# Attention's small products moved among the twelve slots of a batch, with x and oT double-buffered

**Profile.** One profiled execution on the slowest core, in us unless ns is written; L12 is line 12 of the kernel. 1 busy time (PEld: TensorE's weight loads), 2 busy tenths in 40 slices (PEclk: granted clock), 3 DMA queues, 4 the chain that ended last, 5 costly groups with the idle time before them and its releaser, 6 DMA issues.

```text
span 682.9 us, 15559 instructions
## 1 busy us (share of the span) xinstructions
PE 578.1 (85%) x4578; PEld 464.2 (68%) x4578; DVE 451.6 (66%) x1808; ACT 408.6 (60%) x1290; POOL 215.5 (32%) x149
## 2 busy tenths in 40 slices
PE   2346688998997999999999999999746999999996
PEld 1114466676775767667767767767526699999995
DVE  6694779789889797797897797565645443333322
ACT  3661475868767587687787787787833443333320
POOL 6567746776777777730000000000000000000001
PEclk9997898999999899999999999999986999999999
DMA  1734666566566555641221221212182000000001
GB/s 29 165 41 76 106 157 104 77 104 113 81 106 103 77 101 92 108 93 38 58 55 44 60 53 45 64 49 51 38 318 92 4 21 23 23 23 23 23 23 28
DMA packets 89348, 49.22 MB, mean 72 GB/s; under 512 B 60092, under 2 KB 88396, under 8 KB 89048
## 3 DMA queue, kind: packets, MB, share of 16 engines
q1 hardware_dynamic: 70616, 36.01, 19.8%
q0 software_dynamic: 18688, 12.67, 14.7%
HBM read 32.98 MB, written 15.58 MB: 71 GB/s over the span
## 4 chain that ended last, share of the span: by engine, by line
PE 60%; DVE 16%; ACT 12%; issue 7%; DMA 2%; SPq 2%; DVEq 0%; ACTq 0%
PE psum L1115 12%; PE psum L1273 10%; PE psum L1283 9%; ACT prob L537 5%; PE psum L1136 5%; PE psum L1181 5%; PE psum L1238 5%; PE psum L1106 5%; PE psum L1168 3%; DVE prob L833 2%; PE psum L1243 2%; ACT late L546 2%; DVE shared L715 1%; ACT r_sb L562 1%; PE psum L1123 1%
## 5 line engine op out<-in xcount | busy, mean ns | idle before, releaser
L537 ACT ACTIVATE prob<-prob,smin 128x256 f32<-128x256 f32 x384 | 192.5, 515 | 0.4 <-DVE smin L833 0.4
L833 DVE CUSTOM_DVE_ANT_0 prob<-psum,near 128x256 f32<-128x256 f32 x384 | 142.3, 419 | 44.9 <-PE psum L1106 33.9
L1136 PE MATMUL psum<-ident,prob 128*128 128x128 f32 x768 | 118.5, 278 | 22.7 <-ACT late L546 16.4
L1136 PEld LDWEIGHTS psum<-ident,prob 128*128 128x128 f32 x768 | 90.1, 142 | 41.3 <-ACT prob L537 12.7
L546 ACT ACTIVATE late<-psum 128x512 f32<-128x512 f32 x128 | 76.4, 597 | 17.4 <-PE psum L1136 17.4
L537 ACT ACTIVATION_READ_ACCUMULATOR prob<-prob,smin 128x1 f32 x384 | 80.1, 209 | 0.0
L488 POOL DMA_DIRECT2D by_row<-shared x2 | 1.1, 576 | 249.1 <-DVEq L1013 249.1
L670 ACT ACTIVATE late<-psum 128x512 f32<-128x512 f32 x48 | 28.7, 597 | 77.6 <-PE psum L1273 77.6
L1283 PE MATMUL psum<-shared,late 128*128 128x192 f32 x384 | 65.3, 327 | 0.0
L1283 PEld LDWEIGHTS psum<-shared,late 128*128 128x128 f32 x384 | 62.0, 190 | 0.7 <-issue 0.7
L1115 PE MATMUL psum<-xT,wk 128*128 128x256 f32 x192 | 50.1, 399 | 12.0 <-ACT kT L570 12.0
(11 more groups left out here) (161 smaller groups left out, 1028.0 us busy)
## 6 DMA issues: line engine op xcount, KB each, us to landing
rel_terms<-r_sb SPq DMA_DIRECT2D x48, 252.0 KB, 2.3
near<-rel_terms SPq DMA_DIRECT2D x384, 24.0 KB
near<-in_win SPq DMA_DIRECT2D x1, 3840.0 KB, 12.9
wout<-in_wout SPq DMA_DIRECT2D x1, 2880.0 KB, 10.2
out_y<-h SPq DMA_DIRECT2D x16, 96.0 KB
out_y<-h SPq DMA_DIRECT2D x16, 91.5 KB
shared<-in_w SPq DMA_DIRECT2D x1, 768.0 KB, 5.9
shared<-in_w SPq DMA_DIRECT2D x1, 576.0 KB, 8.0
```

What stands on the lines that cost most here:

```text
L537: ins = act.activation(prob[:, m, c, :], prob[:, m, c, :], ACT.Exp, bias=smin[:, m, c:c + 1], scale=-1.0, accum_out=rsum[:, g, c, hg:hg + 1])
L833: last = dve.tensor_tensor_reduce(prob[:, m, c, :], psum[:, S0 + hg, c * T:(c + 1) * T], rel[:, g, c, hg, REL_AT[c]:REL_AT[c] + T], 1.0, B ...
L1136: last = nc.tensor.transpose(psum[:, T0 + k % 2, t * T + c * P:t * T + (c + 1) * P], prob[:, k % RING, c, t * P:(t + 1) * P], ident[:, :])
```

**Timings so far.**

| | before |
|---|---|
| time, median of 3 runs | 685.66 us (685.19 to 685.98) |
| the profiled execution: time / span | 684.72 / 682.9 us |
| busy over the span: PE, PEld, DVE, ACT, POOL | 85%, 68%, 66%, 60%, 32% |
| chain that ended last, by engine | PE 60%, DVE 16%, ACT 12%, issue 7% |
| 330 to 380 us (steady attention): PE, DVE, ACT busy of 50.00 us | 46.74, 40.09, 39.35 |
| 180 to 230 us (attention beside gathers and embedding): the same | 42.27, 42.64, 35.56 |
| 560 to 683 us (feed-forward): the same of 123.00 us | 117.19, 38.46, 35.46 |

**Reference program.**

```python
h = embeddings(...)                      # 16 x 256 x 192
x = layernorm(h)
qkv = x @ qkv_w.T + qkv_b                # 12 heads of 16
attn_scores = einsum('bhtd,bhsd->bhts', q, k)
rel_emb = rel_pos_emb[clip(s - t, -16, 16) + 16]
rel_scores = einsum('bhtd,tsd->bhts', q, rel_emb)
attn = softmax((attn_scores + rel_scores) * 16 ** -0.5)
out = einsum('bhts,bhsd->bhtd', attn, v)
h = h + out @ out_w.T + out_b
h = h + feed_forward(layernorm(h))
```

**Patch.** Twelve heads are evicted by the two engines in a new dealing: VectorE takes slots 1, 5, 8, 9 where it took 1, 3, 7, 11. The transposed x (xTs) and the attention output (oT) get two buffers. The products move as follows (TensorE's slot and bank):

| product | before | after |
|---|---|---|
| terms of group 0 | slot 1, after the last P.V output, UB | slot 1, ahead of it, UB |
| q2, k0 | slot 2, UB | slot 2, UB |
| k1, k2 ("k12") | slot 3, UB | slot 3, WB |
| v | slot 3, WB | slot 10, UB |
| terms of group 1 | slot 6, UB | slot 4, UB |
| output projection of the sequence before | slot 4, UB | slot 6, UB |
| q0, q1 of the sequence after the next ("q01") | slot 11, UB | slot 11, WB |

ScalarE's copies of terms go to slots 1, 5, 9 (before 1, 6, 8) and stand ahead of its copies of o; the kT copies and VectorE's reads move along.

```diff
-DVE_SLOTS = (1, 3, 7, 11)
+DVE_SLOTS = (1, 5, 8, 9)
...
-        xT = sb("xT", [P, 2, T])
+        xTs = sb("xTs", [P, 2, 2, T])
+        xT = xTs[:, 0, :, :]
...
-            oT = sb_b("oT", [P, GRP, T])
+            oT = sb_b("oT", [P, 2, GRP, T])
...
-        R_SLOTS = (1, 6, 8)
+        R_SLOTS = (1, 5, 9)
...
-        NORM_ODD = {1: (0,), 3: (1,), 4: (2,), 8: (3,), 9: (4,)}
+        NORM_ODD, NORM_EVEN = {3: (0,), 4: (1,), 8: (2,), 11: (3,)}, {0: (4,), 1: (5,), 3: (6,), 4: (7,)}
...
-                if before and k == 1:
-                    outputs(b - 1, GRP - 1)
-                if now and k in (5, 9):
-                    outputs(b, k // 4 - 1)
                 if ahead and k in R_SLOTS:
                     u, g = b + 1, R_SLOTS.index(k)
                     act.wait_ge(s["r_psum"], u * GRP + g + 1)
@@ -563,27 +561,33 @@
                                    near_t[:, :, TERMS - 1:TERMS]
                                    .to_broadcast([P, TC * HG, right]), ACT.Copy)\
                         .then_inc(s["r_ready"], 1)
-                if ahead and k == 2:
+                if before and k == 1:
+                    outputs(b - 1, GRP - 1)
+                if now and k in (5, 9):
+                    outputs(b, k // 4 - 1)
+                if ahead and k == 3:
                     u = b + 1
 
                     act.wait_ge(s["q_ready"], (u + 1) * 2)
                     act.activation(kT[:, 1 - r, 0, :], psum[:, UB, T:2 * T], ACT.Copy)\
                         .then_inc(s["k_ready"], 1)
-                if ahead and k == 3:
+                if ahead and k == 4:
                     u = b + 1
                     act.wait_ge(s["qk_psum"], (u + 1) * 3)
                     act.activation(kT[:, 1 - r, 1:GRP, :].rearrange("p g t -> p (g t)"),
-                                   psum[:, UB, :], ACT.Copy).then_inc(s["k_ready"], 1)
+                                   psum[:, WB, :], ACT.Copy).then_inc(s["k_ready"], 1)
+                if ahead and k == 10:
+                    u = b + 1
                     act.wait_ge(s["v_psum"], u + 1)
                     act.activation(v1[:, 1 - r, :, :, 0:HD],
-                                   psum[:, WB, 0:TC * D]
+                                   psum[:, UB, 0:TC * D]
                                    .rearrange("p (c h d) -> p c h d", c=TC, d=HD), ACT.Copy)\
                         .then_inc(s["v_ready"], 1)
                 if ahead2 and k == 7:
                     u = b + 2
                     act.wait_ge(s["xT_psum"], u + 1)
-                    act.activation(xT[:, 0, :], psum[:, WB, 0:T], ACT.Copy)
-                    act.activation(xT[0:LAST, 1, :], psum[0:LAST, WB, T:2 * T], ACT.Copy)\
+                    act.activation(xTs[:, r, 0, :], psum[:, WB, 0:T], ACT.Copy)
+                    act.activation(xTs[0:LAST, r, 1, :], psum[0:LAST, WB, T:2 * T], ACT.Copy)\
                         .then_inc(s["xT_ready"], 1)
...
-                                      psum[:, UB, :].rearrange("p (g t) -> p g t", g=2),
+                                      psum[:, WB, :].rearrange("p (g t) -> p g t", g=2),
                                       q_mask[:, None, :].to_broadcast([P, 2, T]), ALU.mult)\
                         .then_inc(s["q_ready"], 1)
-                if ahead and k == 2:
-                    u = b + 1
-                    dve.wait_ge(s["qk_psum"], u * 3 + 2)
-                    dve.tensor_tensor(qT[:, 1 - r, 2, :], psum[:, UB, 0:T], q_mask[:, :],
-                                      ALU.mult).then_inc(s["q_ready"], 1)
                 if before and k == 2:
-                    outputs(b - 1, GRP - 1)
+                    outputs(b - 1, 1 - r, GRP - 1)
                 if now and k in (6, 10):
-                    outputs(b, k // 4 - 1)
+                    outputs(b, r, k // 4 - 1)
                 if now and k in (2, 6, 10):
 
                     g = k // 4
@@ -874,9 +873,14 @@
                     dve.tensor_copy(rinvs[:, :, :, :],
                                     rinv[:, :, :, None].to_broadcast([P, TC, HG, ROW])).then_inc(
                         s["inverse"], 1)
-                if ahead2 and k == 4:
+                if ahead and k == 2:
+                    u = b + 1
+                    dve.wait_ge(s["qk_psum"], u * 3 + 2)
+                    dve.tensor_tensor(qT[:, 1 - r, 2, :], psum[:, UB, 0:T], q_mask[:, :],
+                                      ALU.mult).then_inc(s["q_ready"], 1)
+                if ahead2 and k == 5:
                     xn_rows(b + 2)
-                if before and k == 5:
+                if before and k == 7:
                     u = b - 1
                     dve.wait_ge(s["out_psum"], u + 1)
                     rows = h[:, bass.ds(u * TC, TC), :]
@@ -889,12 +893,12 @@
                 if k % HG == 0:
                     sums(b, k, now, ahead)
 
-            def outputs(b, g):
+            def outputs(b, r, g):
 
                 dve.wait_ge(s["o_ready"], b * GRP + g + 1)
 
-                wait(dve, s["out_psum"], b)
-                dve.tensor_tensor(oT[:, g, :], o_sb[:, :], psum[:, WB, T:2 * T], ALU.mult)\
+                wait(dve, s["out_psum"], b - 1)
+                dve.tensor_tensor(oT[:, r, g, :], o_sb[:, :], psum[:, WB, T:2 * T], ALU.mult)\
                     .then_inc(s["oT_ready"], 1)
...
-            def projected(column, w, at):
+            def projected(bank, column, w, at, ru):
 
                 for t in range(2):
-                    last = mm(psum[:, UB, column * T:(column + 1) * T],
-                              w[:, t, at * P:(at + 1) * P], xT[:, t, :],
+                    last = mm(psum[:, bank, column * T:(column + 1) * T],
+                              w[:, t, at * P:(at + 1) * P], xTs[:, ru, t, :],
                               start=t == 0, stop=t == 1)
                 return last
 
@@ -1141,52 +1145,42 @@
                     scores(b, r, k // HG + 1)
                 if k == 8 and ahead:
                     scores(b + 1, 1 - r, 0)
+                if ahead and k == 1:
+
+                    pe.wait_ge(s["q_ready"], (b + 1) * 2 + 1)
+
+                    if now:
+                        pe.wait_ge(s["v_ready"], b + 1)
+                    terms(b + 1, 1 - r, 0)
                 if before and k == 1:
 
                     pe.wait_ge(s["oT_ready"], b * GRP - 1)
                     outputs(b - 1, 1 - r, GRP - 1)
-                if ahead and k == 1:
-
-                    pe.wait_ge(s["q_ready"], (b + 1) * 2 + 1)
-                    terms(b + 1, 1 - r, 0)
                 if ahead and k == 2:
                     u = b + 1
 
                     pe.wait_ge(s["r_ready"], u * GRP + 1)
-                    projected(0, wq, 2)
-                    projected(1, wk, 0).then_inc(s["qk_psum"], 1)
+                    projected(UB, 0, wq, 2, 1 - r)
+                    projected(UB, 1, wk, 0, 1 - r).then_inc(s["qk_psum"], 1)
                 if ahead and k == 3:
                     u = b + 1
 
-                    pe.wait_ge(s["k_ready"], u * 2 + 1)
-                    projected(0, wk, 1)
-                    projected(1, wk, 2).then_inc(s["qk_psum"], 1)
                     if before:
                         pe.wait_ge(s["oT_ready"], b * GRP)
-                    for c in range(TC):
-                        for t in range(2):
-                            last = mm(psum[:, WB, c * D:(c + 1) * D], xT[:, t, c * P:(c + 1) * P],
-                                      wv[:, t, :], start=t == 0, stop=t == 1)
-                    last.then_inc(s["v_psum"], 1)
-                if before and k == 4:
-                    u = b - 1
-                    pe.wait_ge(s["oT_ready"], (u + 1) * GRP)
-
-                    pe.wait_ge(s["k_ready"], 2 * (min(b + 2, B) if isinstance(b, int) else b + 2))
-                    if not ahead:
-                        pe.wait_ge(s["r_ready"], B * GRP)
-                        wait(pe, s["h2_ready"], u)
-                    for c in range(TC):
-                        for g in range(GRP):
-                            last = mm(psum[:, UB, c * D:(c + 1) * D],
-                                      oT[:, g, c * P:(c + 1) * P], wo[:, g, :],
-                                      start=g == 0, stop=g == GRP - 1)
-                    last.then_inc(s["out_psum"], 1)
+                    projected(WB, 0, wk, 1, 1 - r)
+                    projected(WB, 1, wk, 2, 1 - r).then_inc(s["qk_psum"], 1)
+                if ahead and k == 4:
+                    u = b + 1
+
+                    pe.wait_ge(s["q_ready"], u * 2 + 2)
+                    pe.wait_ge(s["k_ready"], u * 2 + 1)
+                    terms(u, 1 - r, 1)
                 if now and k in (5, 9):
 
                     g = k // 4 - 1
                     if g == 0 and ahead:
-                        pe.wait_ge(s["v_ready"], b + 2)
+                        pe.wait_ge(s["v_ready"], b + 1)
+                        pe.wait_ge(s["k_ready"], b * 2 + 4)
                     elif g == 0:
```

(62 more changed lines are left out.)

**Forecast.** TensorE was taken to bound the kernel between 75 and 500 us. Waits removed, 21 us (11.0 nearly whole, 2, about 8), against 10 us of new waits: 685.7 - 21 + 10 = 674.7, rounded to 675 us, range 664 to 686.

**Effect.** Run time went down by 4.0%.

The changed kernel takes 659.24 us (median; 654.59 to 661.99) against 685.82 us (685.19 to 686.85) for the kernel before: a ratio of 0.9604, 95% interval 0.9546 to 0.9662. That is 26.6 us less. The profiled execution is the fastest of these: 654.59 us, span 652.8, against 684.72 and 682.9.

What follows compares the result with a forecast made beforehand.

Steps and rivals of the forecast that it cites:

- What bounds the attention phase: Between 75 and 500 us TensorE carries the kernel, standing still 1.62 us of a 25.93 us steady body, its work unchanged.
- k12 in the other bank ends the wait for the k0 copy: First k column: k12's matmuls no longer wait for the k0 copy; the 11.0 us go nearly whole.
- Terms ahead of o give back half of 4.1 us: Before the third q column: terms issued and copied ahead of o give back about half of 4.1, 2 us.
- The eviction's wait falls by 8 of 16.4 us: Before slot 11: VectorE's slot 9 eviction and v in slot 10 take the 0.67 wait in ten or more bodies.
- New waits at the shared bank of P.V, 0.6 us a body, 10 us in all: k12, q01 and x transposes share P.V's bank; VectorE evicts slots 8 and 9: 0.6 us a body, 10 in all.
- The way to slower: Bank's round trip at slots 3, 5, 11, VectorE copies delaying 10, 11: 24 us against 21, 689 us; slower 0.15.

**Why the prediction was wrong in size.**

The prediction was 675 us (664 to 686), faster; measured were 659.24 us. The direction was right and the waits named did end, but the size was not: 10.7 us forecast, 26.6 measured.

- **What bounds the attention phase.** TensorE, whose only idle time in a steady body of before is four stops for ScalarE's copies, 1.62 us of 25.93. This held. Matmuls are as many after as before, and the steady body fell to 24.10 us in the mean (24.85 and 23.34 in turn).
- **The step that failed: a stop was priced at the idle named beside it, and the eviction's term was half of what it should be.** The sum took 21 us of ScalarE's waits away and gave back 10, 11 net. Measured, these waits fell by 29.2 us (11.0 for the k0 copy, 3.3 for copied terms, 14.9 for evictions), all other waits rose by 10.5, and the net is 18.7 us, from 43.1 in 77 stops to 24.4 in 29. The rest had no term: each stop also loses the overlap of two groups of matmuls, and the next group takes longer, 0.22 to 0.27 us a stop in the steady body of before (0.97 us for four), 0.17 in a body beside the gathers. For 48 stops fewer that is 8 to 12 us, an estimate; with the 18.7 it makes 27 to 31, of the 30.1 by which the profiled pair differs. With k12 alone put back into the shared bank, one stop of 1.23 us cost 0.24 us more than its idle. With the order of o (P.V's output) and terms alone put back, three stops with 1.24 us of named idle made a body 2.04 us longer.
- **k12 in the other bank ends the wait for the k0 copy.** Right: 11.0 us went to nothing. Put back alone, the kernel took 676.6 us. The Trainium skill ("Perfetto Trace Analysis", section "Matmuls") advises that independent groups of matmuls rotate through PSUM banks so that the copy out of one overlaps the next group; the trace agrees, with 0.75 us gained at this one place in each body.
- **Terms ahead of o give back half of 4.1 us.** Too small in the sum: it was 3.3 us. And the order is worth far more than that in the new arrangement, since the three copies of terms now share slots with the three copies of o. Put back alone, the kernel took 676.5 us.
- **The eviction's wait falls by 8 of 16.4 us.** It fell by 14.9, the largest miss among the named waits. The term counted the 0.67 us stop alone and not in every body; the 0.18 us stop at slot 8 went too. The output projection now stands between the transposes of slots 6 and 7, which gives ScalarE time to finish; that is read from the trace, as no run moved that product alone. For the 0.67 the reason given was half right. Of "slot 9's eviction goes to VectorE and v fills slot 10", v is enough: with the old dealing alone put back the wait at slot 11 stayed away. The dealing alone in the kernel before took the stop away in one body of two, put a stop of 1.75 us for VectorE in its place in the other, and made the kernel 0.7% slower.
- **New waits at the shared bank of P.V, 0.6 us a body, 10 us in all.** The size was right, 10.5 us over the phase. Not every body has them: in the steady loop 0.45 us for the attention output in that bank and 0.55 for q, 1.00 in every second body, 1.52 with restarts; beside the gathers 1.17 us for the attention output in several bodies. Of the two bodies of the loop the one that stops is the one where VectorE also works on the embedding's statistics ahead of its evictions, and without the embedding (420.85 to 444.18 us) it does not stop. So the bank's round trip alone is not what stops TensorE there, and that the size came out is in part luck.
- **The way to slower** would have needed 0.5 us at three places in every body. Slot 3 and slot 5 showed none in the steady loop.

The main cause of the measured outcome: TensorE's four stops per body behind ScalarE's copies, with their restarts 2.60 us of 25.93, are gone, and stops worth 1.52 us in every second body replace them. The gain needs two moves, k12's bank and the order of terms and o. Undone together they cost the whole gain and a little more, 688.65 us or 0.7% above the kernel before on the same chip; with one of them undone the kernel took 676.6 or 676.5 us, 17 us more than the changed kernel and still 1.1% and 1.3% faster than before. That does not make them the whole of the gain. With both undone the wait for evictions stayed low, 1.7 us against 16.4 before, but the waits for the k0 copy and for copied terms were 19.3 and 14.9 us against 11.0 and 4.1: the new places of the other products and copies end one kind of stop and enlarge the two that these moves then remove.

Less time at the lower clock is not the cause. The granted clock was 1.00 of full speed, the upper level of 2.4 GHz, in the steady bodies of both kernels, and the bodies got shorter there. It has a share in the profiled pair, though: 682.9 us at 0.963 lack 25 us of full speed and 652.8 us at 0.969 lack 20, so by this estimate about 5 of the 30.1 us, some 3 of them in the five early bodies (0.95 before, 0.97 after). The other runs of the changed kernel had 0.954 to 0.961 and lack 26 to 30 us, so the difference of the medians, 26.6 us, owes nothing to it.

What stays open: how the gain would divide over v's place, the output projection's place and the double buffers taken one by one. They were only left in together, and no run put v back, though the largest fall of a single wait, 14.9 us, is the one that v's place bears on. Open too is what the dealing is worth in the finished arrangement: the old one cost 0.88 us in a pair of bodies in the trace, but 666.0 us and 659.2 us have overlapping intervals.

**What to carry to other kernels.**

Count the stops of the bounding engine, not only their idle time: price one at its named idle plus the loss between the start of the group before and the group after, read from a place in the same trace where nothing stops. When a helper engine copies out two things in one slot, let it first copy the one that is ready and whose bank is wanted next; an engine that runs in order makes the second wait for the first one's producer, as ScalarE did here for 1.31 us with ready terms behind. And products, their banks and the order of their copies belong together: here one of two moves without the other gave 1.1% or 1.3%, both gave 4.0%, and the rest of the change without either lost 0.7%.

**What was not expected of the hardware.**

- A stop of TensorE between fp32 groups at full granted clock cost 0.22 to 0.27 us beyond the idle that the trace names, in the steady loop of before: 0.16 us of lost overlap behind transposes, and 0.10 us on a projection or 0.05 on transposes after it.
- At the lower level the same work takes nearly twice as long: in the kernel before, the k12 matmuls at 113.98 us, at a granted clock of 0.50, took 3.78 us, and 1.99 at 359.69 us at 1.00. The stop ahead of them was 2.15 us; a stop of the same length at 87.90 us was followed by the full clock and 1.99 us.
- The profiled runs' mean granted clock differed between 0.946 and 0.970 over kernels with equal work, and executions of the changed kernel by 7.4 us.
